# Making most of the convolution's first mixed rows inside the attention's last two tiles

## The edit

Two buffers, `early`, are held from start to end. In the attention they serve as prod1 and as three of the four qkv buffers, and in the convolution as the mixed buffers of x. During the attention's last two tiles VectorE and GpSimd write quarters 0, 1 and 2 of both images' mixed rows into them, once the attention's last reads of them are done. The convolution block begins with the last quarter alone, and TensorE waits for the zeroed borders of the hidden layer's buffers only ahead of the first pass's second convolution.

```diff
-        qkv = [sb(f"qkv{k}", [P, B, 3 * C]) for k in range(RING)]
+        W3 = B * 3 * C
+        qkv = [top["early"][1][:, W3 * k:W3 * (k + 1)].rearrange("p (b c) -> p b c", b=B) for k in range(RING - 1)]
+        qkv += [sb(f"qkv{RING - 1}", [P, B, 3 * C])[:, :, :]]
...
-        prod1 = sb("prod1", [P, HD, S])
+        prod1 = top["early"][0][:, 0:HD * S].rearrange("p (e s) -> p e s", e=HD)
...
             dve.tensor_tensor(tn2[:, :], b2[:, :], cen2[:, :], ALU.mult).then_inc(tn2_done, 1)
+            if t == TILES - 1:
+                outer_ahead(dve, ((1, 1),))
...
                                      of_half(gel, e), ALU.add, ALU.mult).then_inc(gated_done[e], 1)
+            if t == TILES - 2 and e == 0:
+                outer_ahead(dve, ((0, 0), (0, 1), (1, 0)))
+            if t == TILES - 1 and e == 0:
+                outer_ahead(dve, ((0, 2), (1, 2)))
...
+        def free_for(eng, i):
+            if i == 0:
+                wait(eng, scoresT_mm, DUOS * TILES)
+            else:
+                wait(eng, p2_dve, DUOS * (TILES - 1))
+            wait(eng, edges_zeroed, 1)
+        def written(eng, c):
+            for d in range(2):
+                wait(eng, x_done[d], 8 * (c + 1))
+        def outer_ahead(dve, pieces):
+            for i, c in pieces:
+                free_for(dve, i)
+                written(dve, c)
+                mix_outer(dve, top["mixed_x"][i], top["outer_done"][i], c, x_piece(i, c))
+        def inner_ahead(pool, pieces):
+            for i, c in pieces:
+                free_for(pool, i)
+                written(pool, c)
+                if c == 0:
+                    pool.memset(top["mixed_x"][i][:, 0:SLOTS + 2:SLOTS + 1, :, :], 0.0).then_inc(pads_zeroed, 1)
+                mix_inner(pool, top["mixed_x"][i], top["inner_done"][i], c, x_piece(i, c))
...
         def pool_rstd2(pool, t):
+            if t == TILES - 2:
+                inner_ahead(pool, ((0, 0), (0, 1)))
             wait(pool, var2_done, t + 1)
             wait(pool, rrep_done, t)
             pool.tensor_tensor(rstd2[:, :], var2[:, :], top["half"][:, :], ALU.pow).then_inc(rstd2_done, 1)
+            if t == TILES - 2:
+                inner_ahead(pool, ((1, 0), (1, 1), (0, 2)))
+            if t == TILES - 1:
+                inner_ahead(pool, ((1, 2),))
...
-        ZEROED = 6
+        ZEROED = 4
+        LAST = NC - 1
...
         def pe_products(pe, g, v, q, j):
+            if g == 0 and v == 1:
+                pe.wait_ge(zeroed, ZEROED)
...
         def _(pe):
-            pe.wait_ge(zeroed, ZEROED)
             run(pe, pe_iteration)
...
         def _(dve):
-            for i, c, part in ((0, 0, inner), (0, 1, inner), (0, 0, outer), (1, 0, outer), (0, 1, outer), (1, 1, outer),
-                                (0, 2, inner), (0, 2, outer), (1, 2, outer), (0, 3, inner), (0, 3, outer), (1, 3, outer)):
+            for i, c, part in ((0, LAST, inner), (0, LAST, outer), (1, LAST, outer)):
                 mix_x(dve, -1, i, c, part)
...
         def _(pool):
             for i in range(2):
-                for v in range(2):
-                    pool.memset(mixed[v][i][:, 0:SLOTS + 2:SLOTS + 1, :, :], 0.0).then_inc(zeroed, 1)
+                pool.memset(mixed[1][i][:, 0:SLOTS + 2:SLOTS + 1, :, :], 0.0).then_inc(zeroed, 1)
                 pool.memset(h[i][:, :, 0:PADW:PADW - 1], 0.0).then_inc(zeroed, 1)
-            for i, c, part in ((1, 0, inner), (1, 1, inner), (1, 2, inner), (1, 3, inner)):
+            for i, c, part in ((1, LAST, inner),):
                 mix_x(pool, -1, i, c, part)
...
+def mix_outer(eng, mixed, done, c, x):
+    r = mixed[:, 1 + 8 * c:1 + 8 * (c + 1), 0:2, :].rearrange("p s two j -> p two s j")
+    eng.tensor_tensor(r, column_pairs(x[:, :, 0:HW]), column_pairs(x[:, :, 2:2 + HW]), ALU.subtract).then_inc(done[c], 1)
+def mix_inner(eng, mixed, done, c, x):
+    r = mixed[:, 1 + 8 * c:1 + 8 * (c + 1), :, :]
+    even_odd = column_pairs(x[:, :, 1:1 + HW])
+    eng.tensor_tensor(r[:, :, 2, :], even_odd[:, 0], even_odd[:, 1], ALU.add)
+    eng.tensor_tensor(r[:, :, 3, :], even_odd[:, 1], even_odd[:, 0], ALU.subtract).then_inc(done[c], 1)
...
+            "early": [sb("early0", [P, (SLOTS + 2) * PRODS * DUO]), sb("early1", [P, 9 * 8 * C])],
```

More of the change, by code:

```diff
@@ L478, in attention_block @@
         xr_in = [sem("xr_in0"), sem("xr_in1")]
-        edges_zeroed = sem("edges_zeroed")
+        edges_zeroed, pads_zeroed = sem("edges_zeroed"), sem("pads_zeroed")
         t_mm, t_out = sem("t_mm"), sem("t_out")
@@ L837, in dve_x, with x_piece @@
             dve.scalar_tensor_tensor(x_view(t, d), x_psum(d), cols[:, 4:5], xr_view(k, d), ALU.add, ALU.add).then_inc(x_done[d], 1)
+        def x_piece(i, c):
+            return xs[:, i, 8 * c:8 * (c + 1), :]
+        def free_for(eng, i):
[19 more added lines that the diff above has]
+                mix_inner(pool, top["mixed_x"][i], top["inner_done"][i], c, x_piece(i, c))
         def pool_rstd1(pool, t):
@@ L1030, in conv_steps @@
         xs, cols = top["xs"], top["cols"]
-        mixed = [[sb(f"mixed{v}_{i}", [P, SLOTS + 2, PRODS, DUO]) for i in range(2)] for v in range(2)]
+        mixed = [top["mixed_x"], [sb(f"mixed_h{i}", [P, SLOTS + 2, PRODS, DUO]) for i in range(2)]]
         h = [sb(f"h{i}", [P, SLOTS, PADW]) for i in range(2)]
@@ L1043, in conv_steps @@
         h_done, x_added = of_image("h_done", NC), of_image("x_added", NW)
-        inner_done, outer_done = of_image("inner_done", NC), of_image("outer_done", NC)
+        inner_done, outer_done = top["inner_done"], top["outer_done"]
         result_done = of_image("result_done", NW)
-        ZEROED = 6
+        ZEROED = 4
+        LAST = NC - 1
         E, O = slice(0, C), slice(C, P)
-        def pairs(view):
-            return view.rearrange("p s (j two) -> p two s j", two=2)
+        pairs = column_pairs
         def image(g, i):
@@ L1133, in outer @@
         def outer(eng, v, i, c, x):
-            r = mixed[v][i][:, 1 + CHUNK * c:1 + CHUNK * (c + 1), 0:2, :].rearrange("p s two j -> p two s j")
-            eng.tensor_tensor(r, pairs(x[:, :, 0:HW]), pairs(x[:, :, 2:2 + HW]), ALU.subtract).then_inc(outer_done[i][c], 1)
+            mix_outer(eng, mixed[v][i], outer_done[i], c, x)
         def inner(eng, v, i, c, x):
[L1140 to L1143, removed]
+            mix_inner(eng, mixed[v][i], inner_done[i], c, x)
         def mix_h(eng, g, i, c, part):
@@ L1371, in _, with column_pairs @@
             sp.wait_ge(stored, STORED)
+def column_pairs(view):
+    return view.rearrange("p s (j two) -> p two s j", two=2)
+def mix_outer(eng, mixed, done, c, x):
[6 more added lines that the diff above has]
+    eng.tensor_tensor(r[:, :, 3, :], even_odd[:, 1], even_odd[:, 0], ALU.subtract).then_inc(done[c], 1)
 def program(nc, d):
@@ L1383, in program @@
             "xs": sb("xs", [P, B, SLOTS, PADW]),
+            "early": [sb("early0", [P, (SLOTS + 2) * PRODS * DUO]), sb("early1", [P, 9 * 8 * C])],
         }
+        top["mixed_x"] = [buf[:, 0:(SLOTS + 2) * PRODS * DUO].rearrange("p (s j w) -> p s j w", s=SLOTS + 2, j=PRODS)
+                          for buf in top["early"]]
+        for name in ("inner_done", "outer_done"):
+            top[name] = [[ctx.enter_context(nc.semaphore(f"{name}{i}_{c}")) for c in range(4)] for i in range(2)]
         with ExitStack() as inner:
```

## The program it belongs to

```python
def attention(x):                       # x: [8, 64, 64, 64]
    xc = conv1x1(group_norm(x, 8 groups), ciw) + cib
    t = tokens(xc) + pe                 # at each pixel: 8 tokens (one per image) of 64 channels
    q2, k2, v2 = projections(layer_norm(t))
    attn = softmax(q2 @ k2.T / sqrt(8)) # over the 8 images, 8 heads, at each pixel by itself
    t = (attn @ v2) @ wout.T + bout + t
    a, g = layer_norm(t) @ w1.T + b1, t @ w2.T + b2
    t = (a * gelu(g)) @ w3.T + b3 + t
    return conv1x1(image(t), cow) + cob + x

def conv_steps(x):
    for _ in range(3):
        h = relu(conv3x3(x, w1) + b1)
        x = x + (conv3x3(h, w2) + b2) / 3
    return relu(x)

out = conv_steps(attention(x))
```

## Baseline

| what | value |
|---|---|
| median of 3 runs | 1165.74 us (1165.06 to 1167.67) |
| profiled execution, its own time | 1166.12 us |
| its span | 1164.3 us |
| granted TensorE clock, mean | 0.987 |
| TensorE matmul busy | 1078.2 us (93%) |
| VectorE busy | 1060.3 us (91%) |
| ScalarE busy | 653.4 us (56%) |
| GpSimd busy | 525.9 us (45%) |
| last write of the attention into xs | ends at 606.7 us |
| first operation of the convolution block | starts at 607.0 us |

### Profiler output for the unedited kernel

One profiled execution on the slowest core, in us unless ns is written; L12 is line 12 of the kernel. 1 busy time (PEld: TensorE's weight loads), 2 busy tenths in 40 slices (PEclk: granted clock), 3 DMA queues, 4 the chain that ended last, 5 costly groups with the idle time before them and its releaser, 6 DMA issues. The chain is left out here.

```text
span 1164.3 us, 20990 instructions
## 1 busy us (share of the span) xinstructions
PE 1078.2 (93%) x7238; PEld 604.7 (52%) x7238; DVE 1060.3 (91%) x1481; ACT 653.4 (56%) x1525; POOL 525.9 (45%) x416
## 2 busy tenths in 40 slices
PE   3279999999999999999969999999999999999995
PEld 3167777777777777777633333333333333333331
DVE  5459999999999999999958999999999999999995
ACT  4558888888888888988613232332234232342332
POOL 5134555444554555545323444534435445444440
PEclk9989999999999999999989999999999999999998
DMA  8101111111111111110000000210003000120003
GB/s 304 53 20 28 37 38 29 38 29 37 35 32 29 37 37 33 34 28 20 20 10 1 1 1 1 46 28 1 1 1 73 1 1 1 29 45 1 1 1 73
DMA packets 87544, 35.83 MB, mean 31 GB/s; under 512 B 70209, under 2 KB 86850, under 8 KB 86930
## 3 DMA queue, kind: packets, MB, share of 16 engines
q1 hardware_dynamic: 85634, 33.81, 11.0%
q0 software_dynamic: 768, 0.33, 0.1%
q10 hardware_dynamic: 1040, 0.35, 0.1%
HBM read 26.09 MB, written 8.39 MB: 30 GB/s over the span
## 5 line engine op out<-in xcount | busy, mean ns | idle before, releaser
L1082 PE MATMUL acc<-mixed,cwp 128*128 128x512 f32 x768 | 354.4, 607 | 5.1 <-DVE mixed L1143 2.9
L1082 PEld LDWEIGHTS acc<-mixed,cwp 128*128 128x128 f32 x768 | 139.7, 191 | 218.6 <-issue 214.8
L1100 ACT ACTIVATE y<-acc,cols 128x1024 f32<-128x1024 f32 x96 | 111.6, 1207 | 249.4 <-PE acc L1092 249.4
L1092 PE MATMUL acc<-mixed,cwp 64*64 64x512 f32 x1536 | 184.2, 600 | 11.7 <-POOL mixed L1143 11.5
L842 POOL TENSOR_TENSOR rstd<-var,half 128x8 f32<-128x8 f32 x32 | 80.9, 2527 | 217.6 <-DVE var L733 217.6
L522 DVE TENSOR_TENSOR prod<-qkv 128x1024 f32<-128x1024 f32 x128 | 155.6, 1219 | 7.6 <-POOL qkv L738 7.3
L532 DVE TENSOR_TENSOR prod<-attn,qkv 128x1024 f32<-128x1024 f32 x128 | 155.0, 1235 | 1.1
L1142 POOL TENSOR_TENSOR mixed<-xs 128x256 f32<-128x256 f32 x92 | 83.1, 903 | 156.7 <-DVE xs L1131 156.7
L564 PE MATMUL cb<-consts,prod 128*128 128x128 f32 x1024 | 135.8, 283 | 0.0
L1108 DVE TENSOR_TENSOR y<-y,acc 128x512 f32<-128x512 f32 x192 | 120.5, 678 | 15.9 <-ACT y L1100 15.9
L1116 DVE TENSOR_TENSOR y<-y,acc 128x512 f32<-128x512 f32 x192 | 123.0, 682 | 7.2 <-PE acc L1092 5.2
(11 more groups left out here) (172 smaller groups left out, 1550.1 us busy)
## 6 DMA issues: line engine op xcount, KB each, us to landing
xs<-in_x SPq DMA_DIRECT2D x4, 2048.0 KB, 16.6
xa<-in_x SPq DMA_DIRECT2D x32, 256.0 KB, 2.8
xr<-in_x SPq DMA_DIRECT2D x64, 128.0 KB, 2.9
out_y<-xs SPq DMA_DIRECT2D x32, 256.0 KB, 4.7
cw<-in_L_conv_w POOLq DMA_DIRECT2D x2, 144.0 KB, 4.2
consts<-in_consts ACTq DMA_DIRECT2D x1, 192.0 KB
group<-in_consts SPq DMA_DIRECT2D x1, 64.0 KB
w1n<-in_L_conv_w ACTq DMA_DIRECT2D x1, 64.0 KB
```

The source lines that it names most:

```text
L1082: pe.matmul(psum[PSUM_PAIR[v, q, j]][i][:, :, :], weights(v, i, j).rearrange("p n o -> p (n o)"), mixed[v][i][:, s0:s0 + WIDE, j, :], star ...
L1092: m = pe.matmul(psum[PSUM_PAIR[v, q, j]][i][out, :, :], edge_weights(v, i, j)[rows, :], mixed[v][i][rows, s0 + near:s0 + near + WIDE, j, : ...
L1100: act.activation(pairs(y[i][q][:, :, :]), m1, ACT.Identity, bias=cols[:, (6, 8)[v]:(7, 9)[v]]).then_inc(m1_out[i][q], 1)
```

## Timing with the edit

Run time stayed within half a per cent, down by 0.48%.

The changed kernel took 1160.19 us (median of 6 runs, 1158.45 to 1161.83), against 1165.17 us for the kernel before beside it (6 runs, 1164.95 to 1167.67). The ratio is 0.9952 with a 95% interval of 0.9942 to 0.9962: faster by 5.0 us by the medians, and by 4.4 to 6.8 us by the ratio's interval. The forecast was 1160.9 us, 1158.8 to 1163.4.

What follows compares the result with a forecast made beforehand. It took the kernel to be bound by the hand-over from attention to convolution, where TensorE waits for mixed rows. 5.3 us off, less 0.5 us for added work, gave 4.8 us: 1160.9 us, range 1158.8 to 1163.4.

Steps and rivals of the forecast that it cites:

- The end of the first sixteen products: At the convolution block's start: products start about 607.2 us, end near 614.4 against 620.4 us, gaining 6.0 us at full clock.
- half of a lower-clock stretch lost: In the first sixteen products: if the clock still falls for some 3 us, half is lost and the gain is 4.5 us.
- The estimate of 7.2 us for full clock: At the convolution's start: eight products at full clock take 3.63 us, so sixteen take about 7.2 us.
- The work added to the attention: Attention's last tiles: the pieces made ahead mostly fall into idle time and cost 0.5 us in the sum.
- The three outer pieces: VectorE's gap before the last variance: they take 2.1 us alone or 3.1 beside GpSimd, pushing that variance by up to 0.9.
- GpSimd's inner pieces: Attention's last tiles: they fit into GpSimd's waits, and what they slow on VectorE was put at 0.3 us.
- the sum of 4.8 us: Whole kernel: 5.3 us off for the middle of the two clock cases, less 0.5 us for the added work.
- TensorE's wait at the boundary: Attention to convolution: fourteen of sixteen products come only from 612.2 to 620.4 us, after GpSimd made the second image's rows.
- The way to a slower kernel: Last two attention tiles: added pieces stretch each by 3 us or more, clock staying low; about 1168 us, slower chance 0.04.

## Review

### Why the prediction was right, and where a step of it was not

The cause of the gain is that the inner rows of the second image, which GpSimd makes, are ready when the convolution begins. In the kernel before TensorE made two products at 608.6 us and then waited for GpSimd until 612.2 us; in the changed kernel all sixteen start at 607.7 us and follow without a gap. With the shared buffers alone, and all rows made behind the boundary again, the kernel took 1166.6 us, against 1165.1 us before: no gain. With GpSimd's inner rows alone made ahead it took 1160.7 us, as the whole change does with 1160.2 us. With VectorE's outer rows alone made ahead, and the borders of their buffers zeroed ahead, it took 1163.4 us: a third to a half of the gain, as GpSimd then had less in its way and was done with the fourth operation 1.1 us sooner after its start.

**The end of the first sixteen products.** The forecast was a start at 607.2 us and an end near 614.4 us at full clock, with half of a lower-clock stretch lost otherwise, in the middle 5.3 us of gain. The start came at 607.7 us and the end at 616.6 us, a gain of 3.8 us in the profiled execution, the slowest of six. Sixteen products took 8.9 us there and 7.1 us in a trace in which the clock came back in time (that with the inner rows alone ahead). The estimate of 7.2 us for full clock was good; the start was forecast 0.5 us too early.

**The clock.** The prediction looked at whether it would fall during the products. In the trace it had fallen earlier, at 597.7 us, and had not come back when they began; it returned at 611.3 us. The price on the products, 1.8 us, is near the 1.5 us that was allowed for, but it came about in another way than was told, and the low clock also cost 0.5 us on the attention's last tile, which the forecast did not have. With twelve added matmuls of constants, into a buffer that nobody reads any more, TensorE was kept busy, the clock stayed up and the changed kernel took 1157.2 us, 3.0 us less.

**What the wait cost in clock.** The sum took the gain as if waiting time and clock were separate. They are not: with the same twelve matmuls in the kernel before, the clock was up when the block began and fell at 609.5 us, within the wait for GpSimd, and that kernel took 1164.2 us. With these matmuls on both sides the change is thus worth 6 to 7 us, of which about 4 us is the wait itself and the rest the clock that the waiting lets go. The 4 us is an estimate: from the attention's last write to the end of the sixteen products the two traces differ by 6.7 us, and of these 2.7 us is what the fourteen products took (8.9 us) above fourteen at full clock (6.2 us).

**The work added to the attention.** The forecast took off 0.5 us, because the pieces made ahead would push or slow VectorE's own work. This step failed, on the safe side: the last variance comes at 595.04 us in both traces. The three outer pieces placed ahead of it took 1.89 us in an idle time of 2.20 us, not the 3.1 us that was forecast for them beside GpSimd, as GpSimd had finished the pieces before them at 591.2 us and did not run beside them. GpSimd's inner pieces slowed nothing on VectorE either: its products beside them took 1.21 us as before. The last write did come 0.5 us later, and all of it arises where TensorE's transposes ran at the lower clock, not on VectorE or GpSimd. The trace with the buffers alone, with nothing made ahead, shows the same stretch at another length again (from the last variance to the last write 11.0 us, before 11.7 us, after 12.2 us), as the clock fell at 600.4, 599.1 and 597.7 us in them. Whether the work made ahead has a part in the earlier fall is not shown: there is one trace of each kernel.

So a cost that did not come made room for a clock that was lower than assumed, and the sum of 4.8 us met the measured 5.0 us closer than its terms met theirs. That closeness is in part luck: the mechanism, TensorE's wait at the boundary, was right, while the price of the clock came about otherwise and the added work cost nothing. The way to a slower kernel, tiles stretched by the added pieces, did not open at all.

### What to carry to other kernels

At a boundary between two stages ask which engine's product the first consumer waits for last, and move that one ahead: here GpSimd's rows carried the gain (1160.7 us with them alone, 1160.2 us with all), and those of VectorE could have stayed. A gap on TensorE is worth more than its length where the clock falls in it (here about 4 us of wait and 2 to 3 us of clock), so price a gap with the products behind it at the lower clock. Idle time in a pipeline's last iterations is real room, if the moved pieces are ordered so that the two engines that slow each other do not meet.

### What the runs showed of the hardware

**The clock's fall at the attention's end moves from trace to trace.** The same instructions of the last tile met the fall of the granted clock at 596.8 us (inner rows alone ahead), 597.2 (outer rows alone), 597.7 (the whole change), 599.1 (before) and 600.4 us (buffers alone), and it returned at 607.1, 614.3, 611.3, 606.0 and 617.5 us; in the kernel before it fell again at 609.4 us. In all five TensorE sat idle for 2.0 to 2.2 us ahead of the fall or around it. The windows of the kernel before, and the one of the fall with the inner rows alone ahead and with the buffers alone:

```profile
599.00:600.00 1.00, 0.92 (x2) 0.50 (x4) 0.03 (x1) 0.00 (x0) 0.00 (x0) 0.56 0.00 0
...
605.00:606.00 1.00, 0.72 (x8) 0.00 (x0) 0.14 (x1) 0.00 (x0) 0.00 (x0) 0.52 0.00 0
...
596.00:597.00 1.00, 0.00 (x0) 0.00 (x0) 0.88 (x2) 0.00 (x0) 1.00 (x1) 0.91 0.00 0
...
600.00:601.00 1.00, 1.00 (x4) 0.00 (x0) 0.00 (x0) 0.00 (x0) 0.00 (x0) 0.72 0.00 0
```

The Trainium skill says in "TensorE: Matmul & The Clock Gate", Part 1, that the monitor runs freely and that the place of the change so differs from run to run. The traces are in keeping with it, with 3.6 us between the earliest and the latest fall, but they are of five kernels, one trace each, and the three with rows made ahead have the three earliest falls, so an effect of the kernel is not excluded. Within one kernel the changed kernel's runs, from 1158.5 to 1161.8 us, go with the clock: those at a mean of 0.993 took 1158.5 and 1158.8 us, that at 0.987 took 1161.8 us. The end of the attention is not the only place where this moves the time: the clock also falls once near its start, at 73.6 us in the trace of the kernel before with the added matmuls and at 78.9 us in that of the changed kernel with them, and their last variances come at 595.79 and 594.03 us. Compare traces from a common instruction close to the change.

**GpSimd gives way, or VectorE does, by who comes first.** An inner operation on GpSimd (128 x 256) that was issued just after a VectorE product of two SBUF inputs took 1.42 us, and the VectorE product its usual 1.21 us; the next ones, with no such product beside them, took 0.61 us. At the block's start in the kernel before, four outer pieces on VectorE took 4.17 us beside GpSimd, 1.04 us each, against 0.63 us each in the attention's idle time, and three of GpSimd's operations took 1.06 us in that time. The Trainium skill says in "SBUF — State Buffer", section "Who interferes with whom", that a VectorE instruction with two SBUF inputs contends with a GpSimd instruction that reads SBUF and that issue order decides who is held up; the traces agree, as both were seen, with these numbers.
